# One block for both stages: expert units of the second stage placed before the last output projection of the first

### What is the reference?

```python
def attn(x, ...):                     # B, S, D_IN = 4, 2048, 512; D_HID = 1024; 8 diagonal blocks
    xh = x @ w_in + b_in
    gate_x = sigmoid(bdl(xh, w_gx, b_gx))
    gate_a = sigmoid(bdl(xh, w_ga, b_ga))
    log_a = -8.0 * gate_a * softplus(a_real_param)
    a = exp(complex(log_a, a_imag_param * gate_a))
    xc = complex(xh[..., :512], xh[..., 512:])
    xc = sqrt(maximum(1.0 - exp(2.0 * log_a), 1e-06)) * (gate_x * xc)
    _, h = associative_scan(lambda l, r: (r[0] * l[0], r[0] * l[1] + r[1]), (a, xc), axis=1)
    return concatenate([h.real, h.imag], axis=-1) @ w_out + b_out

def ffn(x, ...):                      # 8 experts, each token goes to 2 by its index
    shared = silu(xf @ sw1 + sb1) * (xf @ sw3 + sb3) @ sw2 + sb2
    for k in range(2):
        exp_ids = (tok * 11 + k * 7919) % 8
        sort_idx = argsort(exp_ids)
        xs = xf[sort_idx].reshape(8, N // 8, 512)
        h = gelu(einsum('enc,ech->enh', xs, w1) + b1[:, None, :], approximate=False)
        out = out.at[sort_idx].add((einsum('enh,ehc->enc', h, w2) + b2[:, None, :]).reshape(N, 512))
    return (shared + out / 2) / 2

x = x + layernorm(attn(layernorm(x)))
x = x + layernorm(ffn(layernorm(x)))
```

### What does the change do?

`LEAD` goes from 4 to 3. Each stage now returns its five engine programs, and one block runs them one after the other. TensorE runs eight units of stage two (four of each of two experts) before the last tile's output projection, which is cut in two halves of two row groups each; the last unit's output product stands between the halves. The first tile of stage two therefore takes its units in another order: old expert, new expert, shared. The pieces of both experts are loaded and split first, the first of them into the buffer `xn`, and the shared pieces after them. VectorE's last recurrence is taken apart into steps, and splits of pieces, low halves of units and the rows' sums stand between them; ScalarE's program is interleaved in the same way. The store of the last tile's rows and their loading for stage two come later in the order. The buffers of both stages are declared in a new order in SBUF, and the last tile uses banks 0 and 1 twice instead of banks 0, 1, 6 and 7.

```diff
-        LEAD = 4
+        LEAD = 3
...
             pe.wait_ge(tanh_done, 2 * HC * NT)
-            pe.wait_ge(x1_ready, G * LAST)
-            for j in range(G):
+
+            def open_bank(j):
                 pe.matmul(out_bank(LAST, j), ones_row[:], bout[:], start=True, stop=False)
-            for c in range(KC):
+
+            def chunk(j, c):
                 pe.wait_ge(h_done, 2 * LAST + 2 * (c + 1))
-                for j in range(G):
-                    for k in (c, c + KC):
-                        mm = pe.matmul(out_bank(LAST, j), h[:, k // KC, k % KC, j * P:(j + 1) * P], wout[:, k],
-                                       start=False, stop=(k == HC - 1))
-                    if c == KC - 1:
-                        mm.then_inc(out_done, 1)
-
-        @block.scalar
-        def _(act):
+                for k in (c, c + KC):
+                    mm = pe.matmul(out_bank(LAST, j), h[:, k // KC, k % KC, j * P:(j + 1) * P], wout[:, k],
+                                   start=False, stop=(k == HC - 1))
+                if c == KC - 1:
+                    mm.then_inc(out_done, 1)
+
+            def first_rows():
+
+                for j in (0, 1):
+                    open_bank(j)
+                for c in (0, 1):
+                    for j in (0, 1):
+                        chunk(j, c)
+                for j in (0, 1):
+                    for c in (2, 3):
+                        chunk(j, c)
+
+            def second_rows():
+
+                for j in (2, 3):
+                    pe.wait_ge(x1_ready, G * LAST + j - 1)
+                    open_bank(j)
+                    for c in range(KC):
+                        chunk(j, c)
+
...
-                rotate(0)
-                rotate(1)
-                gain_cos(t)
-                dve.wait_ge(gcos_done, t + 1)
-                forward(0)
-                forward(1)
-                dve.wait_ge(out_done, G * t)
-                dve.wait_ge(carry_done, t + 1)
-                dve.wait_ge(mag_done, KC * (t + 1))
-                scans(0)
-                back(0)
-                for j in range(G):
-                    y_add(t - 1, j)
-                scans(1)
-                back(1)
-                for c in (2, 3):
-                    rotate(c)
-                    forward(c)
-                    scans(c)
...
-        FIRST = expert_pieces(0) + shared_pieces(0) + shared_pieces(1) + expert_pieces(1)
+        FIRST = expert_pieces(0) + expert_pieces(1) + shared_pieces(0) + shared_pieces(1)
...
-        UN = len(kinds)
-        starts = [sum(2 if x == SHARED else 1 for x in kinds[:k]) for k in range(UN + 1)]
-        HM = starts[UN]
+        first_kinds = [OLD] * KC + [NEW] * KC + [SHARED] * (HS // P)
+        later_kinds = [OLD] * KC + [SHARED] * (HS // P) + [NEW] * KC
...
                     hidden(m, par, k)
-                    if k > 0:
+                    if k > 0 and not (first(m) and k == 2 * KC):
                         output(m, q, par, k - 1)
+                    if first(m) and k == 2 * KC - 1:
+                        last_rows[0]()
+                        output(m, q, par, k)
...
+            def first_units():
+
+                for n in range(KC):
+                    high_of_rows(n)
+                act.wait_ge(shared.first_centred, KC)
+                for n in range(KC, 2 * KC):
+                    high_of_stage(n, 0)
+                last_squares(NT - 2)
+                act.wait_ge(consts_loaded, 16 * 3)
+                for k in range(2):
+                    activate(0, 0, k)
+                    hidden_high(0, k)
+                last_mags(NT - 1)
+                for n in range(2 * KC, 3 * KC):
+                    high_of_stage(n, 1)
+                for k in range(2, 2 * KC):
+                    activate(0, 0, k)
+                    hidden_high(0, k)
+                    for n in {2: (12, 13), 3: (14,), 4: (15,)}.get(k, ()):
+                        high_of_rows(n)
+                act.wait_ge(shared.h_done, 2 * (NT - 1) + 2 * KC)
+                for n in range(4 * KC, 5 * KC):
+                    high_of_stage(n, 2)
+                last_squares(NT - 1, (0, 1))
+                for n in range(5 * KC, 6 * KC):
+                    high_of_stage(n, 3)
+                last_squares(NT - 1, (2, 3))
+                act.wait_ge(piece_centred, KC)
+                for n in range(6 * KC, 7 * KC):
+                    high_of_stage(n, 4)
 
...
+            def first_units():
+
+                def lows(ns):
+                    for n in ns:
+                        in_rows = n < KC or 3 * KC <= n < 4 * KC
+                        low(n, FIRST[n][0], FIRST[n][1], xn[:, n % KC] if in_rows else stage[:, n % RING])
+
+                last_cross()
+                lows(range(KC))
+                last_cosine()
+                lows(range(KC, 2 * KC))
+                last_products()
+                a_y_add(NT - 2, 0)
+                hidden_low(0, 0)
+                for j in range(1, G):
+                    a_y_add(NT - 2, j)
+                hidden_low(0, 1)
+                last_sums()
+                lows(range(2 * KC, 3 * KC))
+                hidden_low(0, 2)
+                last_scans(0)
+                hidden_low(0, 3)
+                last_scans(1)
+                lows((12, 13))
+                last_scans(2)
+                hidden_low(0, 4)
+                lows((14, 15))
+                last_scans(3)
+                hidden_low(0, 5)
+                for c in range(KC):
+                    last_back(c)
+                    if c < 2:
+                        hidden_low(0, 6 + c)
+                dve.wait_ge(consts_loaded, 16 * 3)
+                lows(range(4 * KC, 5 * KC))
+                for j in (0, 1):
+                    last_y_add(j)
+                lows(range(5 * KC, 6 * KC))
+                centre_pieces(dve, shared, [(n % RING, 4, 1.0, 0) for n in range(6 * KC, 7 * KC)])
+                for j in (2, 3):
+                    last_y_add(j)
+                lows(range(6 * KC, 7 * KC))
 
             def step(m, q, hf, par):
                 prev = 1 - hf
...
-        phase_a(nc, d, shared)
-        phase_b(nc, d, shared)
+        a = phase_a(nc, d, shared, ctx)
+        b = phase_b(nc, d, shared, ctx)
+        block = ctx.enter_context(nc.Block())
+
+        @block.sync
+        def _(sp):
+            a.sync(sp)
+            b.sync(sp)
+
+        @block.gpsimd
+        def _(pool):
+            a.pool(pool)
+            b.pool(pool)
+
+        @block.tensor
+        def _(pe):
+            b.pe(pe, a.pe(pe))
+
+        @block.scalar
+        def _(act):
+            b.act(act, a.act(act))
+
+        @block.vector
+        def _(dve):
+            b.dve(dve, a.dve(dve))
 
```

More of the change, by code:

```diff
@@ L14 @@
 import math
+from collections import namedtuple
 import concourse.bass as bass
@@ L43 @@
 SPACER = 72
+Programs = namedtuple("Programs", "sync pool pe act dve")
 def wait(eng, sem, n):
@@ L107, in __init__ @@
         self.piece_centred = sem("f_piece_centred")
+        self.row_piece_loaded = [sem(f"f_row_piece_loaded{k}") for k in range(KC)]
+        self.first_sum = sem("f_first_sum")
+        self.first_mean = sem("f_first_mean")
+        self.first_centred = sem("f_first_centred")
         self.x_bn_done = sem("f_x_bn_done")
@@ L126, in ffn_shared_bias, with centre_first @@
     return shared.xn[:, 3]
+def centre_first(act, shared, n, rows):
+    i, done = n % KC, n - KC if n < 2 * KC else n - 2 * KC
+    act.activation(rows, rows, ACT.Identity, accum_out=shared.y_bn[:, i, 0:1]).then_inc(shared.first_sum, 1)
+    act.wait_ge(shared.first_sum, done + 1)
+    act.activation(shared.y_mv[:, i, 0:1], shared.y_bn[:, i, 0:1], ACT.Copy,
+                   scale=-0.5 / D).then_inc(shared.first_mean, 1)
+    act.wait_ge(shared.first_mean, done + 1)
+    act.activation(rows, rows, ACT.Identity, bias=shared.y_mv[:, i, 0:1],
+                   scale=0.5).then_inc(shared.first_centred, 1)
 def centre_pieces(dve, shared, pieces):
@@ L154, in ffn_rows, with phase_a @@
     return rows[bass.ds(5 * q % NE, 1), :, at].rearrange("o p g d -> p (o g) d")
-def phase_a(nc, d, shared, NT=NT):
+def phase_a(nc, d, shared, keep_sems, NT=NT):
     with ExitStack() as ctx:
@@ L270, in phase_a @@
         back_mul_done = sem("back_mul_done")
-        h_done = sem("h_done")
+        h_done = shared.h_done
         carry_done = sem("carry_done")
@@ L317, in beyond, with run_sync @@
             return isinstance(t, int) and t == NT
-        block = ctx.enter_context(nc.Block())
-        @block.sync
-        def _(sp_):
+        def run_sync(sp_):
             for j in range(G):
@@ L360, in _ @@
                     step(2 * i + (1 + u))
+            w1d = d["w1"].rearrange("e (k p) n -> e k p n", p=P)
+            w2d = d["w2"].rearrange("e (k p) n -> e k p n", p=P)
             step_in(NT - 3)
+            for k in range(KC):
+                sp_.dma_start(shared.stage[:, k], w2d[0, k]).then_inc(shared.piece_loaded[k], 16)
```

(133 more changed lines are left out.)

224 lines of the change are left out of this document (107 added, 117 removed).

### What does the profiler show before the change?

The page is one execution under the profiler, slowest core; times in us unless marked ns, Lnnn a source line. Parts: engine busy times, 40 slices in busy tenths (PEclk is TensorE's granted clock), DMA queues, the critical chain, the costliest instruction groups (busy, mean ns, idle before and its releaser), DMA issues.

```text
span 2791.5 us, 29601 instructions
## 1 busy us (share of the span) xinstructions
PE 2735.5 (98%) x11072; PEld 2041.8 (73%) x11072; DVE 1523.0 (55%) x1654; ACT 1303.1 (47%) x2090; POOL 236.3 (8%) x310
## 2 busy tenths in 40 slices
PE   6899999999999899999999999999999999999999
PEld 5566555666556468888888888888888888888887
DVE  7999999999999974242242232232323223224222
ACT  7888888888888633331331322322223223223132
POOL 0111111111112000010010000100100001001000
PEclk9999999999999999999999999999999999999999
DMA  3012111112111141100100100101010011011000
GB/s 129 16 50 85 46 45 45 45 60 75 45 45 46 62 146 46 61 34 1 53 23 19 50 12 34 46 15 35 25 36 35 1 61 35 0 57 38 1 16 16
DMA packets 60261, 118.00 MB, mean 42 GB/s; under 512 B 4214, under 2 KB 4342, under 8 KB 60024
## 3 DMA queue, kind: packets, MB, share of 16 engines
q1 hardware_dynamic: 60152, 116.51, 12.0%
HBM read 82.95 MB, written 33.55 MB: 42 GB/s over the span
## 4 chain that ended last, share of the span: by engine, by line
PE 63%; ACT 0%; DVE 0%; issue 0%; POOL 0%; POOLq 0%; ACTq 0%; DVEq 0%
PE psum L1318 13%; PE psum L1320 12%; PE psum L1319 12%; PE psum L1370 8%; PE psum L1372 8%; PE psum L1371 8%; PE psum L1312 1%; ACT L1440 0%; ACT psum L1440 0%; DVE w_lo L1515 0%; ACT xn L1467 0%; ACT hid_hi L1457 0%; DVE y_bn L135 0%; DVE rows L1558 0%; DVE hid_lo L1531 0%
## 5 line engine op out<-in xcount | busy, mean ns | idle before, releaser
L1531 DVE TENSOR_TENSOR hid_lo<-psum,hid_hi 128x512 fp32r<-128x512 f32 x256 | 177.1, 692 | 530.3 <-ACT hid_hi L1457 530.3
L1524 DVE SCALAR_TENSOR_TENSOR psum<-psum,b_s,xn 128x512 f32<-128x512 f32 x128 | 97.1, 759 | 632.4 <-PE psum L1320 631.1
L523 PE MATMUL psum<-wout,h 128*128 128x512 f32 x960 | 420.8, 594 | 0.0
L1318 PE MATMUL psum<-xt_hi,sw_hi 128*128 128x512 f32 x1024 | 398.3, 389 | 0.0
L1319 PE MATMUL psum<-xt_lo,sw_hi 128*128 128x512 f32 x1024 | 398.3, 389 | 0.0
L1320 PE MATMUL psum<-xt_hi,sw_lo 128*128 128x512 f32 x1024 | 398.3, 389 | 0.0
L523 PEld LDWEIGHTS psum<-wout,h 128*128 128x128 f32 x960 | 181.0, 190 | 222.9 <-issue 217.2
L1457 ACT ACTIVATE hid_hi<-psum 128x512 fp32r<-128x512 f32 x256 | 153.3, 599 | 363.7 <-DVE psum L1524 359.6
L1431 ACT ACTIVATE xn<-psum,b_s 128x512 f32<-128x512 f32 x128 | 88.3, 690 | 424.7 <-PE psum L1320 424.6
L491 PE MATMUL psum<-xt_hi,w_hi 128*128 128x512 f32 x512 | 232.8, 455 | 12.8 <-DVE xt_lo L772 12.8
L1440 ACT ACTIVATE psum<-psum,b_r 128x512 f32<-128x512 f32 x128 | 84.7, 662 | 326.6 <-PE psum L1320 326.4
(11 more groups left out here) (173 smaller groups left out, 4706.8 us busy)
## 6 DMA issues: line engine op xcount, KB each, us to landing
rows<-in_x SPq DMA_DIRECT2D x31, 1024.0 KB, 5.6
stage<-in_w SPq DMA_DIRECT2D x72, 256.0 KB, 3.3
x_rows<-rows SPq DMA_DIRECT2D x16, 1024.0 KB, 4.3
rows<-x_rows SPq DMA_DIRECT2D x16, 1024.0 KB, 5.4
out_rows<-rows SPq DMA_DIRECT2D x15, 1024.0 KB, 4.2
stage<-in_sw SPq DMA_DIRECT2D x24, 256.0 KB, 3.4
b_ex<-in_b_r SPq DMA_DIRECT2D x9, 256.0 KB, 5.5
wout<-in_w_out SPq DMA_DIRECT2D x1, 2048.0 KB, 9.8
```

What stands on the lines that cost most here:

```text
L523: mm = pe.matmul(bank, h[:, k // KC, k % KC, j * P:(j + 1) * P], wout[:, k], start=(k == 0 and not bias_first), stop=(k == HC - 1 and bias ...
L1318: pe.matmul(bank, w_hi[:, kc, at], xt_hi[:, kc], start=(kc == 0), stop=False)
L1531: dve.tensor_tensor(hid_lo[:, k % 2], bank, hid_hi[:, k % 2].bitcast(F32), ALU.subtract).then_inc(hid_lo_done, 1)
```

### How fast was the old version?

| what | value |
|---|---|
| time, median of 3 runs | 2794.29 us (2794.21 to 2794.4) |
| profiled execution, its own time | 2793.24 us |
| its span | 2791.5 us |
| TensorE busy | 2735.5 us (98%) |
| VectorE busy | 1523.0 us (55%) |
| ScalarE busy | 1303.1 us (47%) |
| VectorE busy in 100 to 700 us (stage one) | 579.7 of 600 us |
| TensorE busy in 960 to 1020 us (the seam) | 46.4 of 60 us |
| VectorE busy in 960 to 1020 us | 51.2 of 60 us |

### What was expected?

The prediction took TensorE to set the pace on both sides of the seam, idle only at the start and the seam. It summed 2794.3 - 19.2 + 4 + 2.9 = 2782 us, range 2776 to 2789.

### Did it help?

The edit saved 0.64% of the run time.

The changed kernel takes 2776.05 us (median of 4 runs, 2775.41 to 2776.24) against 2794.35 us before (4 runs, 2794.21 to 2794.59): 18.3 us less. The ratio is 0.9936, its 95% interval 0.9924 to 0.9948. The profiled execution took 2776.24 us, its span is 2774.4 us; the span before was 2791.5 us, so 17.1 us of the difference can be looked for in the two traces.

The account below looks back on a forecast made before the run.

Parts of the forecast that it names:

- the main mechanism: At the seam: eight expert units ahead of the last projection let VectorE's last recurrence run beside them; up to 19.2 us.
- How much can go: At the start and the seam: 14.9 us of TensorE's waits and 4.3 us of clock, up to 19.2 us in all.
- What stays: At the seam: 4 us of new short waits, for low halves behind scans and rotations and for late-split shared pieces.
- The step that failed: Second tile: the fourth projection moves behind the wait for ScalarE's evacuation, 2.9 us later; no loss expected in steady tiles.
- The other side: Steady tiles: TensorE also waits for ScalarE's evacuation, 1.3 us in each of 14 tiles, 18 us, giving 2800 us; slower 0.05.
- the ring: First stage's projections: three ahead instead of four cost 2.9 us at the start, with no loss in the steady tiles.

### Why was the prediction right, and where a step missed?

The prediction said 2782 us, a gain of 12.3 us; measured were 2776.05 us, a gain of 18.3 us. The direction and the main mechanism were right, the sum was 6 us short, and one step of it failed. The range went down to 2776 us, so the measured time lies at its very edge, within 0.05 us; that it lies inside is luck.

- **The main cause.** TensorE bounds the kernel, and at the seam between the stages it stood still, mostly for VectorE's recurrence of the last tile and the row sums that queue behind its first chunk: 15.6 us of waits, and 4.4 us of clock lost (granted clock 0.74 and 0.91 in two stretches of 20 us). With eight expert units ahead of the last output projection the waits are 2.9 us and the granted clock is 1.00. That is 12.7 + 4.4 = 17.1 us of the 17.7 us by which the stretch from about 940 us to the end is shorter. It was shown by putting the units back behind the projection, with VectorE's work in a plain order, and leaving one block, the new places and the early splitting in: that kernel took 2790.81 us, beside 2792.91 us for the kernel before on the same chip, with 15.2 us of waits and a clock of 0.67 in the first stretch. What one block and the earlier splitting bring is the smaller part, 2.4 us by the spans in that kernel and by estimate up to 6.4 us, as its new order of the recurrence made TensorE's first wait 4.0 us longer (13.1 against 9.1 us). The new places in SBUF change a tile of the first stage by 0.03 us at most.
- **How much can go.** The prediction counted 14.9 us of waits and 4.3 us of clock. The clock's 4.3 us and the 4.4 us above are the same sum over the same rows, so they agree of necessity; what the measurement adds is that all of it went. The waits were 15.6 us: a wait of 0.7 us for the first unit's low half was left out.
- **What stays.** It allowed 4 us of short waits, for low halves of units that queue behind scans and rotations and for the shared weights' pieces. Measured were 2.9 us, 1.1 us less, and only in part for these reasons. The wait for a unit's low half (0.9 us) came from ScalarE, which loads a table for 1.28 us and has the high half ready at 967.84 us; VectorE starts the low half 0.2 us later. The wait for a weight piece (1.6 us) did come from VectorE's queue, behind a scan, but at the new expert's second matrix. Of the shared units one waited, 0.4 us, for ScalarE's activation.
- **The step that failed: three projections ahead cost 2.9 us, "nothing behind it has slack to take this up", "in the steady tiles I expect no loss there".** The loss at the start was there and even larger, 3.7 us at the first output projection (bias matmul at 113.67 us against 109.96), but it was put together otherwise than the prediction had it, as one projection of 2.9 us that moves behind the second tile's wait: 2.1 us were lost before the second tile began, through a new wait of 2.6 us in the first, and 1.6 us inside the second. That 2.9 lies near 3.7 us is in part luck. And the steady tiles did not stay as they were: they take 59.05 us in place of 59.29 (59.27 on average over fourteen), and 14 of them give 14 x 0.22 = 3.1 us back. At the seam 0.6 us of the loss is left. The prediction read TensorE as busy without a gap in these tiles and took that for TensorE at its limit. Two runs hold the cause to the ring's order: the changed kernel with four ahead goes back to 59.25 us a tile and is 1.2 us ahead at 940 us (its time is 2774.86 us), and the kernel before with three ahead has tiles of 59.08 us in place of 59.29 and stands 1.2 us later at 940 us. So three ahead is a small cost in this change, about 1 us, and not a gain; the start alone differs by as much (1.1 us) among three kernels with the same first stage.
- **The other side.** The prediction's rival, a new wait for ScalarE in every steady tile, did not come: no wait of TensorE is listed between 100 and 930 us in the changed kernel. Its 1.3 us a tile stood in none of the rows that the prediction read.
- **The sum of the misses.** 2.3 us (the ring, 2.9 predicted and 0.6 found), 1.1 us (short waits), 0.7 us (the wait left out) make 4.1 us, and the clock 0.1 us. Of the other 1.8 us, 1.2 us are not in the traces: the spans differ by 17.1 us and the medians by 18.3, as the profiled execution of the kernel before took 2793.24 us and not 2794.3. The last 0.6 us are not explained; 0.3 us of them go when the clock's cost is summed over stretches of 1 us (4.7 us in place of 4.4).

Why the tile is shorter with three projections ahead is read from the traces and not tested by itself. VectorE's timeline in the kernel before, and then the weight loads of TensorE, at the second output projection:

```profile
161.86 2.48 DVE L772 TENSOR_TENSOR xt_lo<-psum,xt_hi 128x512 fp32r<-128x512 f32 x4 [0.30 <-ACT xt_hi L592]
```

```profile
162.68 0.30 PEld L523 LDWEIGHTS psum<-wout,h 128*128 128x128 f32 x2 [0.82 <-issue]
163.22 0.19 PEld L523 LDWEIGHTS psum<-wout,h 128*128 128x128 f32 x1 [0.24 <-issue]
```

The same place in the changed kernel:

```profile
165.03 2.48 DVE L819 TENSOR_TENSOR xt_lo<-psum,xt_hi 128x512 fp32r<-128x512 f32 x4
```

```profile
165.84 0.19 PEld L544 LDWEIGHTS psum<-wout,h 128*128 128x128 f32 x1 [0.26 <-issue]
166.25 0.19 PEld L544 LDWEIGHTS psum<-wout,h 128*128 128x128 f32 x1 [0.22 <-issue]
```

The output projection of the tile before may start only when the low half of the next rows is split off (`xt_lo`), which frees its bank. With four ahead ScalarE has two gates to read between its last evacuation of a projection and the high half, which comes late, VectorE waits 0.30 us for it, and the first weight load of the projection stands 0.82 us after the load before it, where 0.24 us is usual. In the changed kernel there is one gate between them, VectorE waits for nothing, and the gap is 0.26 us. The matmul rows hide this, since a matmul counts up to its modelled end, which reaches over the gap: TensorE is shown busy all the time in both. The Trainium skill, in "Perfetto Trace Analysis", section "Identifying the Most-Contended Engine", says that matmul busy time is no good measure of how near TensorE is to its limit, because matmuls are pipelined, and points, beside the share of peak FLOP/s, to the busy share of the weight loads instead. The two traces agree: matmul busy us are 300.0 of 300 from 100 to 400 us in both kernels while the tile differs by 0.24 us, and weight loads are busy 180.2 us before and 181.9 us after.

The gap is 0.56 us longer with four ahead and the tile only 0.24 us, since a load can run ahead of its matmul: in the changed kernel the load stands at 165.84 us and the first matmul of the projection at 166.25 us, in the kernel before they stand at 162.68 and 162.69 us (timelines of TensorE, before and after):

```profile
162.69 7.13 PE L523 MATMUL psum<-wout,h 128*128 128x512 f32 x16
```

```profile
166.25 7.03 PE L544 MATMUL psum<-wout,h 128*128 128x512 f32 x16
```

So by this reading the part of the gap that the lead covers costs nothing. The other two kernels bear the reading out: at the third output projection the same gap is 0.83 us before, 0.82 in the changed kernel with four ahead, and 0.26 with three ahead in both. VectorE's own wait is the weaker sign, as the kernel before with three ahead still shows 0.2 us of it in some tiles, without the gap.

### What carries over to other kernels?

Where one stage ends in another engine's chain, put the next stage's independent work of the bounding engine ahead of the chain's consumer, and enough of it to last until the whole chain is done; work that lasts only until the first piece leaves a wait at every piece, and with only four units ahead the granted clock fell too (0.91 and 0.74). An engine shown as busy without a gap may still be held up by a little in every round of a loop: compare the length of the round before and after, and look at the gaps between weight loads. Parts of a change that ride along (here three projections ahead) are worth one run by themselves.

### What did the runs show of the hardware that was not expected?

- Several short waits cost more clock here than one long wait. A single wait of 13.1 us cost about 2.5 us of clock (0.67 over 6.93 busy us, then 0.99 over 20), while four waits of 1.4 to 3.2 us with 3.0 to 5.4 us of matmuls between them cost 5.6 us (0.91 over 14.11 busy us, 0.74 over 16.77). In stretches of 1 us the clock stood at 0.50 from 967 to 980 us around the long wait, but TensorE was idle until 975.6 us and so lost little; around the short waits it stood at 0.50 from 987 to 989 and from 1001 to 1010 us, with TensorE at work for most of it. Waits of 0.9 and 1.6 us between long busy stretches, in the changed kernel, cost none: the granted clock stayed at 1.00 from 960 to 1060 us.
- The clock has two levels, 1.2 and 2.4 GHz; in the kernel before the granted clock was 0.50 from 970 to 975 us, right after the 9.1 us wait, so TensorE ran at the lower one. In the second tile of the changed kernel fp32r matmuls of 512 columns start every 0.43 us after the 9.34 us wait, and every 0.23 us later. The Trainium skill, in "TensorE: Matmul & The Clock Gate", section "Part 1: The HAM clock gate (the "warmup" mystery)", gives 426.7 ns and 215.7 ns as start-to-start times at the two levels; the first agrees, the second is 5% below the 227 ns seen here.
- The places of the buffers in SBUF hardly matter here: with the ring's order held the same, tiles took 59.05 and 59.08 us with three ahead, and 59.25 and 59.27 us with four, in the new and the old places.
